# Two products of a recommender layer made and rounded one at a time, and one weight piece moved

### What is the reference?

```python
B, F, D = x_emb.shape          # 512, 39, 16
x = x_emb
for W in (W0, W1):             # (128, 39*39), (128, 128*39), float32
    last = x.shape[1]
    inter = (x[:, :, None, :] * x_emb[:, None, :, :]).reshape(B, last * F, D)
    x = jnp.einsum('bid,hi->bhd', inter, W)
    outs.append(x.sum(axis=-1))
return jnp.concatenate(outs, axis=-1)
```

### What was edited?

Step B's two products become two instructions on VectorE, with a semaphore of their own for the first one (tile 2). ScalarE rounds the two in two instructions, and VectorE subtracts in two; TensorE still waits for the second subtraction. Chunks 0 to 2, whose products are not split, keep the single product instruction. In the tail, ScalarE and VectorE work p parts 2 and 3 ahead of the third w1 piece, and ScalarE works p parts 4 and 5 ahead of the last chunk's copies of p.

```diff
@@ -167,6 +167,9 @@
         s_loaded = [sem(f"s_loaded{k}") for k in range(2)]
         product_done = [sem(f"product_done{s}") for s in range(3)]
         high_done = [sem(f"high_done{s}") for s in range(2)]
+
+        third_done = sem("third_done")
+        third_high_done = sem("third_high_done")
         low_done = [sem(f"low_done{s}") for s in range(2)]
         step_done = [sem(f"step_done{s}") for s in range(4)]
         x1_out = sem("x1_out")
@@ -324,11 +327,17 @@
 
             def high(c, s):
                 act.wait_ge(product_done[s], c + 1)
-                if c == WHOLE_PAIRS and s == 1:
+                if s == 1:
+                    act.activation(z_high[:, 3, :], z[:, 3, :], ACT.Copy).then_inc(high_done[1], 1)
+                else:
+                    act.activation(z_high[:, 0:2, :], z[:, 0:2, :], ACT.Copy).then_inc(high_done[0], 1)
+
+            def high_third(c):
+                act.wait_ge(third_done, c - WHOLE_PAIRS + 1)
+                if c == WHOLE_PAIRS:
 
                     act.wait_ge(step_done[3], WHOLE)
-                tiles = slice(2 * s, 2 * s + 2)
-                act.activation(z_high[:, tiles, :], z[:, tiles, :], ACT.Copy).then_inc(high_done[s], 1)
+                act.activation(z_high[:, 2, :], z[:, 2, :], ACT.Copy).then_inc(third_high_done, 1)
 
             def x1_to_sbuf(c):
                 act.wait_ge(step_done[3], c + 1)
@@ -408,6 +417,7 @@
                 p_to_sbuf(c - 2, 3)
                 turned_to_sbuf(c - 1)
                 if c + 1 < CHUNKS:
+                    high_third(c + 1)
                     high(c + 1, 1)
                 else:
                     late_w1_to_high(1)
@@ -421,12 +431,14 @@
             for g in range(GROUPS):
                 p_to_sbuf(CHUNKS - 2, g)
             turned_to_sbuf(CHUNKS - 1)
-            late_w1_to_high(2)
             late_p_to_high(2)
             late_p_to_high(3)
+            late_w1_to_high(2)
+            late_p_to_high(4)
+            late_p_to_high(5)
             for g in range(GROUPS):
                 p_to_sbuf(CHUNKS - 1, g)
-            for part in range(4, LATE_PARTS):
+            for part in range(6, LATE_PARTS):
                 if part == LATE_HALF:
                     act.wait_ge(p_out, GROUPS * CHUNKS)
                 late_p_to_high(part)
@@ -451,11 +463,18 @@
                         dve.wait_ge(step_done[2], c - 1)
                     to = z_whole[:, c % 2]
                     first, second = row[:, 2:3, :].to_broadcast([P, 2, CW]), row[:, 1:4:2, :]
-                dve.tensor_tensor(to, second, first, ALU.mult).then_inc(product_done[s], 1)
+                if s == 1 and c >= WHOLE_PAIRS:
+                    dve.tensor_tensor(z[:, 2, :], row[:, 0, :], row[:, 3, :], ALU.mult).then_inc(third_done, 1)
+                    dve.tensor_tensor(z[:, 3, :], row[:, 1, :], row[:, 3, :], ALU.mult).then_inc(product_done[1], 1)
+                else:
+                    dve.tensor_tensor(to, second, first, ALU.mult).then_inc(product_done[s], 1)
 
             def low(c, s):
+                if s == 1:
+                    dve.wait_ge(third_high_done, c - WHOLE_PAIRS + 1)
+                    dve.tensor_tensor(z_low[:, 2, :], z[:, 2, :], z_high[:, 2, :].bitcast(F32), ALU.subtract)
                 dve.wait_ge(high_done[s], c - WHOLE_PAIRS + 1)
-                tiles = slice(2 * s, 2 * s + 2)
+                tiles = slice(3 * s, 3 * s + 2 - s)
                 dve.tensor_tensor(z_low[:, tiles, :], z[:, tiles, :], z_high[:, tiles, :].bitcast(F32),
                                   ALU.subtract).then_inc(low_done[s], 1)
 
@@ -532,8 +551,10 @@
             late_w1_to_low(1)
             late_p_to_low(0)
             late_p_to_low(1)
+            late_p_to_low(2)
+            late_p_to_low(3)
             late_w1_to_low(2)
-            for part in range(2, LATE_PARTS):
+            for part in range(4, LATE_PARTS):
                 late_p_to_low(part)
 
         @block.tensor
```

### What did one profiled run look like?

The page is one execution under the profiler, slowest core; times in us unless marked ns, Lnnn a source line. Parts: engine busy times, 40 slices in busy tenths (PEclk is TensorE's granted clock), DMA queues, the critical chain, the costliest instruction groups (busy, mean ns, idle before and its releaser), DMA issues.

```text
span 154.7 us, 2226 instructions
## 1 busy us (share of the span) xinstructions
PE 144.5 (93%) x816; PEld 102.3 (66%) x816; DVE 119.5 (77%) x109; ACT 96.4 (62%) x161; POOL 27.5 (18%) x53
## 2 busy tenths in 40 slices
PE   6789999999999999999999999999999979999993
PEld 3234445666676766666666766666666869999992
DVE  3487795798978889797988879897964879998600
ACT  3113516685566966667666669665599999975300
POOL 8000071313031303304031230213000000000000
PEclk9999999999999999999999999999999999999999
DMA  4999999696676968684965878234000001000101
GB/s 152 357 359 326 380 295 347 168 364 191 239 212 210 285 185 328 142 316 121 349 221 178 292 178 317 74 89 119 0 0 0 0 4 70 0 4 0 34 0 34
DMA packets 9994, 26.85 MB, mean 174 GB/s; under 512 B 2732, under 2 KB 5804, under 8 KB 8192
## 3 DMA queue, kind: packets, MB, share of 16 engines
q1 hardware_dynamic: 7568, 22.31, 43.5%
q0 software_dynamic: 2416, 4.41, 9.1%
HBM read 23.09 MB, written 0.52 MB: 153 GB/s over the span
## 4 chain that ended last, share of the span: by engine, by line
DVE 42%; PE 27%; ACT 15%; issue 10%; DMA 4%; SPq 1%; ACTq 0%
DVE z L454 19%; DVE z_low L459 11%; ACT z_high L331 10%; DVE z_whole L454 9%; PE x_acc L553 8%; DMA x_in<-x_rows 4%; PE x_acc L622 3%; PE x_acc L621 3%; PE x_acc L620 3%; PE out_acc L620 2%; PE out_acc L622 2%; PE out_acc L621 2%; ACT late L372 2%; ACT late L383 1%; ACT p L349 1%
## 5 line engine op out<-in xcount | busy, mean ns | idle before, releaser
L331 ACT ACTIVATE z_high<-z 128x1024 fp32r<-128x1024 f32 x26 | 27.5, 1059 | 26.8 <-DVE z L454 26.8
L459 DVE TENSOR_TENSOR z_low<-z,z_high 128x1024 fp32r<-128x1024 f32 x26 | 31.9, 1226 | 14.1 <-ACT z_high L331 14.1
L454 DVE TENSOR_TENSOR z<-x_in 128x1024 f32<-128x1024 f32 x31 | 37.8, 1220 | 4.6 <-DMA x_in<-x_rows 3.1
L553 PE MATMUL x_acc<-z_whole,w_whole 128*128 128x512 f32 x64 | 30.1, 593 | 0.0
L349 ACT ACTIVATE p<-p_acc 128x320 f32<-128x320 f32 x64 | 23.9, 435 | 4.0 <-PE p_acc L599 3.7
L299 POOL DMA_DIRECT2D s_tile<-sq_high x28 | 14.2, 514 | 67.4 <-PE x_acc L575 36.9
L559 PE MATMUL x_acc<-z_high,w_high 128*128 128x512 f32 x52 | 21.9, 420 | 3.8 <-DVE z_low L459 3.7
L599 PEld LDWEIGHTS p_acc<-blocks,x1t 64*128 64x128 f32 x256 | 17.9, 187 | 6.1 <-issue 6.0
L497 DVE TENSOR_TENSOR p_low<-p,late 128x1024 fp32r<-128x1024 f32 x18 | 21.0, 1221 | 1.0 <-ACT late L383 0.9
L599 PE MATMUL p_acc<-blocks,x1t 64*128 64x160 f32 x256 | 21.7, 309 | 0.0
L560 PE MATMUL x_acc<-z_low,w_high 128*128 128x512 f32 x52 | 20.5, 394 | 0.0
(11 more groups left out here) (54 smaller groups left out, 184.8 us busy)
## 6 DMA issues: line engine op xcount, KB each, us to landing
x_in<-x_rows SPq DMA_DIRECT2D x14, 1024.0 KB, 5.4
w_in<-w SPq DMA_DIRECT2D x13, 192.0 KB, 6.2
s_tile<-sq_high POOLq DMA_DIRECT2D x28, 72.0 KB, 4.0
x_in<-x_rows SPq DMA_DIRECT2D x2, 768.0 KB, 5.5
blocks<-x_groups SPq DMA_DIRECT2D x64, 20.0 KB, 3.9
x_sq<-x_squares POOLq DMA_DIRECT2D x5, 256.0 KB, 5.9
s_tile<-sq_low POOLq DMA_DIRECT2D x14, 72.0 KB, 5.7
landed<-w SPq DMA_DIRECT2D x2, 256.0 KB, 6.1
```

The lines of the kernel that those rows point to most:

```text
L331: act.activation(z_high[:, tiles, :], z[:, tiles, :], ACT.Copy).then_inc(high_done[s], 1)
L454: dve.tensor_tensor(to, second, first, ALU.mult).then_inc(product_done[s], 1)
L459: dve.tensor_tensor(z_low[:, tiles, :], z[:, tiles, :], z_high[:, tiles, :].bitcast(F32), ALU.subtract).then_inc(low_done[s], 1)
L553: mm = pe.matmul(acc, weights, moving, start=(t == 0), stop=False)
```

### How fast was the old version?

| What | Value |
|---|---|
| time, median of 3 runs | 156.97 us (156.87 to 157.05) |
| the profiled execution's own time | 156.87 us |
| span of that profile | 154.7 us |
| busy: TensorE, VectorE, ScalarE | 144.5, 119.5, 96.4 us |
| one chunk in the loop (step B rounding at 63.74 us, the next at 70.71 us) | 6.97 us |
| VectorE on one pair of products, 128 x 1024 | 1.22 us |
| VectorE idle ahead of the subtractions, 26 of them | 14.1 us |
| granted TensorE clock | full in all 40 slices |

### Did it help?

Faster: a run takes 3.6% less time than it did.

The changed kernel takes 151.29 us (median of 4 runs, 151.23 to 151.48) against 156.94 us before: a ratio of 0.9641, 95% interval 0.9625 to 0.9658, or 5.65 us less. The profiled execution took 151.48 us with a span of 149.4 us.

The account below looks back on a forecast made before the run. The prediction took VectorE's step B hand-over to pace the loop, with TensorE the limit afterwards. Loop 4.8 us plus tail 0.9 us made 5.7 us less, so 151.3 us, between 149.9 and 153.7.

Parts of the forecast that it names:

- What bounds the loop: Steady loop: VectorE paces everything through step B's hand-over, idle 1.12 us while ScalarE rounds; TensorE has no other recorded wait there.
- VectorE's new chain: Step B split in halves: subtractions end about 2.66 us after the first product starts, against 3.58 before.
- The new limit: Loop after the change: TensorE becomes the limit at about 6.55 to 6.7 us a chunk; VectorE needs about 6.3.
- The term that was mis-sized: the loop: Loop gain is what TensorE can give back: 13 times 0.25 to 0.43, 3.3 to 5.6 us, likely 4.8.
- TensorE's slow start: Step B matmuls: second follows 0.33 us behind first, usual step 0.23; with idle time, up to about 0.4 us a chunk.
- the upper bound: Loop gain at most 0.43 us in each of 13 chunks, 5.6 us in all.
- The lower bound: Loop gain at least 0.25 us, TensorE's idle time, in each of 13 chunks, 3.3 us in all.
- The tail: TensorE's 1.2 us wait for the p part behind the third w1 piece mostly goes, part 4 slightly late: 0.9 us gained.
- The way to be slower: ScalarE's third rounding, behind the turned copy and TensorE's transposes, keeps the 6.97 us period; with tail stall about 157.9 us; slower 0.06.
- The other half of the fear: Tail: late copies of the last chunk stall the p parts after it by 1 us.

### Why was the prediction right, and where its terms were off?

The main cause, outright: the two engines' work on step B now overlaps, so VectorE's last subtraction comes before TensorE needs it and not after. With that split alone the kernel took 152.47 us against 156.99, 4.52 of the 5.65 us; the same small instructions without the overlap took 160.51 us.

- **What bounds the loop.** The forecast said that VectorE paces it through the 1.12 us in which it stands idle for ScalarE's rounding. That held, though TensorE was busy for 93% of the span: the idle time gone, the chunk fell from 6.975 to 6.641 us and TensorE's 13 recorded waits vanished.
- **VectorE's new chain.** Forecast: the last subtraction ends 2.66 us after the first product starts, against 3.58 before. Measured: 2.67 us (59.91 to 62.58). The half-size instructions were priced from other rows of the trace, 0.69 us for a 128 x 512 subtraction and 0.61 us for a ScalarE square of that size, which stood in for the rounding; they took 0.68 to 0.69 and 0.63 us. The Trainium skill, "VectorE: DVE Perf Modes", section on the TRN2 errata, gives (N + 151) / 0.96 ns for a float32 addition of two tensors, measured there as 691 ns at N = 512; by the formula an estimate for 1,024 is 1,224 ns. The trace agrees, for products and subtractions too (0.69 and 1.22 us).
- **The new limit.** The forecast had TensorE pace the loop at 6.55 to 6.7 us and put the gain at what TensorE can give back, not at the 0.9 us that VectorE is freed of. The chunk took 6.64 us, and 13 more VectorE products of 0.28 us left it at 6.64 (151.42 us). Of 0.9 us freed, 0.33 reached the time. For VectorE itself the forecast had about 6.3 us of work a chunk; the added product, 0.21 us from its start to the next instruction's, shows only that it is no more than about 6.43 (6.64 less 0.21).
- **The term that was mis-sized: the loop.** Forecast 4.8 us, from 0.25 to 0.43 us in each of 13 chunks; with the split alone the kernel gained 4.52 (4.22 to 4.74 by the interval). The forecast took TensorE's slow start, 0.33 us from the first to the second step B matmul where the usual step is 0.23, for a result of the wait, and added it to the recorded idle time. It is not: after the change no wait stands ahead of that matmul, and the second still follows 0.34 us behind (64.13 to 64.47). Even with it, 0.28 and 0.10 make only 0.38 us; no row gives the 0.43 of the upper bound. The lower bound was too low for another reason. The recorded idle time counts from the modelled end of the p matmuls, 1.36 us after their start, but step B's first matmul can start 1.29 us after it. So 0.32 us came back in a usual chunk (1.61 less 1.29), a little more than the 0.28 of idle time recorded (3.7 / 13), and 0.62 us in the first of the 13 (1.90 less 1.28), together about 4.5.
- **The tail.** Forecast 0.9 us, as the 1.2 us wait goes and p part 4 then comes a little late. With the reordered tail alone the kernel gained 1.16 us (155.83 against 156.99), with an interval of 0.88 to 1.33 that holds the 0.9. In the traces the stretch from the last chunk's p matmuls to the last matmul shrank from 26.78 us (125.13 to 151.91) to 25.79 (120.81 to 146.60), by 0.99. The small loss at part 4 is there: its first matmul starts 0.27 us behind the one before it (124.94 to 125.21), where the step is 0.12. It costs 0.15 us.
- **The way to be slower.** Feared was that the first product's rounding, placed behind the copy of the turned chunk, ties ScalarE to TensorE's transposes. It does stand behind that copy, but in all 13 chunks the rounding's wait was for VectorE's product (6.7 us in total); in one of them the copy ended at 60.22 us and the rounding then waited 0.42 us. The copy was not what held it up. The other half of the fear, that the late copies of the last chunk's p stall later parts by 1 us, did not come either: TensorE has no recorded wait in the tail.

The sum came to 151.3 us with two terms off in opposite directions: 0.3 us too much for the loop, and too little for the tail, 0.26 by the run with that half alone and 0.09 by the traces. That they nearly cancelled is luck, so the sum's closeness says less than the terms do.

### What carries over to other kernels?

Where two engines hand a tile to and fro (make, round, subtract), look at the idle time in the middle of the hand-over: cutting the tile in two can pay when that idle time is longer than what the extra instructions cost and another engine waits for the result. Here it was 1.12 us of idle time against 0.36 us a chunk (3.85 us from the first product to the next chunk's in halves without the overlap, 3.49 in one piece). Price the gain by the next engine in line: 0.9 us freed on VectorE was worth 0.33, because TensorE had lost only that much to it. Where a tail feeds TensorE part by part, order the feeding engines' work by when each piece is needed: the third w1 piece is first needed at p part 6, so parts 2 and 3 belong ahead of it.

### What did the runs show of the hardware?

- The price of a split can be read off: the same two products, roundings and subtractions in halves and without overlap took 3.85 us from the first product to the next chunk's, in one piece 3.49 us. VectorE was 77% busy before and idle inside the hand-over; there the smaller operations won once they overlapped, at 2.1 us more VectorE time (121.6 against 119.5). The Trainium skill, "Perfetto Trace Analysis", section "Optimizing Scalar/DVE Operations", says that grouping into larger operations can help if the engine is saturated, and that breaking up instructions may finish work sooner where ScalarE or VectorE are not saturated but cause bubbles on other engines. The trace agrees with the second: TensorE's 3.7 us of waits for step B went.
- The first 128 x 512 matmul behind the p matmuls, which are of another shape (64 x 160 on half the rows), lasts 0.51 us, with the second 0.34 us behind it, whether TensorE waited ahead of it (0.51 and 0.34 us at 66.11 us of the trace before) or not (the same at 64.13 us of the trace after). What of the switch costs that, no run here isolates.
